# Attention on TensorE: the turn of a finished unit's output moved between the second group's masks and strips, its first values right behind the first strips

### Which function is being tuned?

```python
scores = jnp.einsum('bhtd,bhsd->bhts', q, k) * scale
scores = scores + bias[None]            # first attention: ALiBi, causal
attn = jax.nn.softmax(scores, axis=-1)
out = jnp.einsum('bhts,bhsd->bhtd', attn, v)
return jnp.einsum('btc,dc->btd', out, Wo)
...
mask = build_mask(t, ATTN_MODE, LOCAL_ATTN_CTX)   # second attention: causal, 32 back
scores = jnp.where(mask[None, None], scores, -jnp.inf)
```

### What was edited?

The function fill is split into masks and products. In a step the values of half 0 now follow the strips of half 0 directly; then come the masks of half 1, then the wait for the shared bank's reader and the turn, then the strips of half 1.

```diff
-            def fill(s, half):
+            def masks(s, half):
...
                 u, w = s, s - LEAD
...
                     for j in range(2):
                         pe.matmul(t_ps[:, j, cfg.t_at:cfg.t_at + cfg.mask_width], ident_bf[:, :], mask_t[:, :],
                                   start=True, stop=False, skip_group_check=True)
+
+            def products(s, half):
+
+
+                u, w = s, s - LEAD
+                if has(u):
+                    s_ps = ring[slot_of["s", u, half]]
+                if has(w):
+                    t_ps = ring[slot_of["t", w, half]]
                 for late in (1, 0):
...
             for s in steps:
                 t, w = s // 4, s - LEAD
-                fill(s, 0)
+                masks(s, 0)
+                products(s, 0)
+                if has(w - 1):
+                    probs_values(w - 1, 0)
+                masks(s, 1)
                 misc_read(s - 1)
                 if has(w - 2):
                     turn_output(w - 2)
-                if has(w - 1):
-                    probs_values(w - 1, 0)
-                fill(s, 1)
+                products(s, 1)
                 if has(w - 1):
                     probs_values(w - 1, 1)
                 if has(w - 2):
```

### What did one profiled run look like?

The page is one execution under the profiler, slowest core; times in us unless marked ns, Lnnn a source line. Parts: engine busy times, 40 slices in busy tenths (PEclk is TensorE's granted clock), DMA queues, the critical chain, the costliest instruction groups (busy, mean ns, idle before and its releaser), DMA issues. The chain is left out here.

```text
span 1485.0 us, 29326 instructions
## 1 busy us (share of the span) xinstructions
PE 1174.4 (79%) x10121; PEld 851.9 (57%) x10121; DVE 796.3 (54%) x2342; ACT 659.8 (44%) x1396; POOL 471.3 (32%) x623
## 2 busy tenths in 40 slices
PE   3899999967899999966878859999999511089991
PEld 2455555435688888755666735555555411089991
DVE  3566556523566676535666535555554322167773
ACT  2466666544555555313333324555554411055550
POOL 3423322014555555300000032322220145735551
PEclk9999999988899999987999968999999655589996
DMA  4633343104445544309900023233221001122216
GB/s 144 212 132 119 115 156 131 52 2 159 165 165 171 172 168 164 132 19 322 295 0 0 0 92 130 110 123 121 101 105 49 1 29 34 53 71 73 73 56 181
DMA packets 96919, 163.20 MB, mean 110 GB/s; under 512 B 10616, under 2 KB 69184, under 8 KB 90320
## 3 DMA queue, kind: packets, MB, share of 16 engines
q1 hardware_dynamic: 86608, 141.60, 28.2%
q0 software_dynamic: 8672, 19.07, 4.2%
q10 hardware_dynamic: 1504, 0.79, 0.2%
HBM read 81.88 MB, written 79.00 MB: 108 GB/s over the span
## 5 line engine op out<-in xcount | busy, mean ns | idle before, releaser
L384 DVE TENSOR_REDUCE a_seg_max<-a_ring 128x6 f32<-128x768 f32 (+1 forms) x256 | 219.4, 857 | 195.1 <-PE a_ring L521 195.0
L328 ACT ACTIVATE a_probs<-a_ring 128x768 f32<-128x768 f32 (+1 forms) x256 | 186.5, 729 | 189.1 <-PE a_ring L531 189.0
L265 POOL TENSOR_TENSOR a_qk_rows<-a_qk,a_qk_rows 128x256 fp32r<-128x256 f32 x64 | 45.4, 729 | 339.0 <-ACT a_qk_rows L301 339.0
L521 PE MATMUL a_ring<-a_strips 31*128 31x256 f32 x1024 | 133.8, 340 | 4.2 <-DMA a_strips<-strip_scratch 4.2
L531 PE MATMUL a_ring<-a_strips 32*128 32x256 f32 x1024 | 128.4, 328 | 0.0
L551 PE MATMUL a_o_ps<-a_probs,a_v_aug 128*32 128x128 f32 (+2 forms) x2048 | 126.1, 319 | 0.0
L521 PEld LDWEIGHTS a_ring<-a_strips 31*128 31x128 f32 x1024 | 79.4, 191 | 65.9 <-issue 60.3
L506 PE MATMUL a_ring<-a_mask_s,ident_bf 128*128 128x256 bf16 (+1 forms) x512 | 107.4, 293 | 0.2 <-ACT a_qk L296 0.2
L512 PE MATMUL a_ring<-a_mask_t,ident_bf 128*128 128x256 bf16 (+1 forms) x512 | 102.1, 281 | 4.6 <-DVE a_seg_max L384 2.7
L1828 POOL DMA_INDIRECT returned<-ffn_y_rows,ffn_back_index x78 | 74.7, 958 | 82.8 <-DVE ffn_y_rows L2015 70.6
L893 POOL DMA_INDIRECT moa_q_pick<-query_rows,moa_q_index x64 | 63.4, 991 | 95.2 <-issue 87.2
(11 more groups left out here) (335 smaller groups left out, 2930.2 us busy)
## 6 DMA issues: line engine op xcount, KB each, us to landing
a_strips<-strip_scratch SPq DMA_DIRECT2D x32, 1024.0 KB, 4.8
strip_scratch<-a_qk_rows SPq DMA_DIRECT2D x96, 256.0 KB, 2.8
slots<-blank SPq DMA_DIRECT2D x8, 2210.0 KB, 19.9
query_rows<-moa_q_rows SPq DMA_DIRECT2D x32, 512.0 KB
moa_masks<-mask_scratch SPq DMA_DIRECT2D x16, 1024.0 KB, 5.8
moa_band_in<-band_scratch SPq DMA_DIRECT2D x32, 192.0 KB, 3.0
ffn_slot_in<-slots SPq DMA_DIRECT2D x39, 130.0 KB, 2.2
band_scratch<-moa_band SPq DMA_DIRECT2D x16, 256.0 KB, 3.9
```

Source lines behind the costliest of these rows:

```text
L328: act.activation(probs[u % 2][:, lo:lo + 2, :], ring[slot_of["t", u, half]][:, :, cfg.t_at:cfg.t_at + W], ACT.Exp, scale=scale).then_inc(p ...
L384: dve.tensor_reduce(seg_max[:, lo:lo + 2, u % GROUPS, :], src, mybir.AxisListType.X, ALU.max, negate=True).then_inc(s_reduced, 1)
L521: mm = pe.matmul(s_ps[:, j, (1 - late) * SEQ:(2 - late) * SEQ], rows[:, 0, late * P:(late + 1) * P], rows[:, 1, :], start=False, stop=(lat ...
```

### How long did it take before?

| | |
|---|---|
| time, median of 3 (lowest to highest) | 1486.37 us (1484.54 to 1490.52) |
| the profiled execution: time, span | 1487.01 us, 1485.0 us |
| TensorE busy, share of the span | 1174.4 us, 79% |
| VectorE busy | 796.3 us, 54% |
| ScalarE busy | 659.8 us, 44% |
| TensorE busy from 160 to 200 us (first attention) | 37.90 of 40 us |
| TensorE busy from 1000 to 1040 us (second attention) | 37.79 of 40 us |
| granted clock in both stretches | 1.00 |

### What was predicted before the run?

TensorE, close to continuously fed in the first attention, was taken to set the step by its own order. 28.4 us of waiting gone less 23 us new gave 5, with small waits 7 us less: 1479 us, range 1468 to 1490.

### What happened to the run time?

New time over old: 0.991, so faster.

| | before | after |
|---|---|---|
| time, median of 12 runs each (lowest to highest) | 1490.57 us (1484.54 to 1494.68) | 1474.22 us (1471.39 to 1481.82) |
| the profiled execution: time, span | 1487.01 us, 1485.0 us | 1477.15 us, 1475.2 us |
| TensorE busy | 1174.4 us | 1181.5 us |

The ratio is 0.991 (95% interval 0.9894 to 0.9926): 0.009 x 1490.57, about 13 us faster, with 11 to 16 us inside the interval (the two medians lie 16 us apart).

A forecast was written before the change was run, and what follows sets the result against it.

The forecast's parts named there:

- the wait for the bank would go: In front of the turn, both attentions: all 28.4 us of waiting for reads of the shared bank goes, in two steps of four.
- the second group's later masks would then wait for the first reduction: Second group's later masks reuse the bank VectorE reduces; they wait in nearly every step, until 1.56 us after the strips' start.
- about 2.15 us from strips to strips: First attention: 1.56 + 0.23 + 0.37 us, against 1.92 in a step that did not wait; about 14 us over 64 steps.
- The 0.37 us from the turn to what follows it: The turn's time in the first attention's step, 192.67 - 192.30, used as the last term of the 2.15 us.
- The sum of 5 us: Both attentions: 28.4 us of waiting gone less 23 us of new waiting, as gain.
- a forecast of 7: Whole kernel: 7 us less, 1479 us; faster by over 0.5% had chance 0.46, within 0.5% 0.40.
- the 2 us added for small waits: Other steps: a little more gain than the 5 us where small waits go too, giving the forecast of 7 us less.
- The cost was put at 23 us: Masks' new wait: 0.2 us in 64 steps, about 14 us, in the first attention; 0.14 us, 9 us, in the second.
- The relief was put at the 28.4 us: Idle time in front of the turns in both attentions, all of it expected to go.
- The way to slower: VectorE's output rows right before its second reduction delay next step's masks by some 0.2 us, 25 us lost; slower 0.14.
- The 1502 us named for it: Kernel time if the output rows delay the masks in every one of 128 steps, 25 us lost.

### Why the direction was right and the gain about half of the measured one

The main cause: in the order before, the turn (the transpose of a finished output) came right behind the first score products (strips) of its step and waited there until ScalarE or VectorE had read the shared PSUM bank that it writes, which held TensorE up in three steps of four; behind the first values and the second group's masks that wait is covered. With everything changed but this wait, left in its old place, the kernel took 1490.44 us, 0.9995 of the kernel before; with the wait moved too it takes 0.991.

The sum, by median starts of TensorE's products in the traces, for the 58 steps (14.5 batches of four steps) of each attention that hold both kinds of scores; a first half of a step runs from the strips of its first group to those of its second:

- The bank's wait, gone. Over the shortest first half the four steps of a batch lasted 0.67, 0.26, 0 and 0.13 us more before the change in the first attention (2.59, 2.18, 1.92, 2.05), and 0.68, 0.35, 0 and 0.08 in the second: 2.17 us per batch of both, times 14.5 is 31 us.
- The reduction's wait, new. The second group's "t" masks, which reuse the bank that VectorE's first reduction of the step reads, follow the "s" masks after 0.55 us in place of 0.23 in the first attention; in the second, after 0.51 (0.60 in the step whose shared bank held the projection) in place of 0.25. That is 4 x 0.32 = 1.28 us and 1.13 us per batch, 14.5 x (1.28 + 1.13) = 35 us lost.
- The turn, cheaper. Between the strips and the values it put the values off by 0.37 us; between the masks and the strips it puts the strips off by 0.23 us (0.54 from masks to strips, where 0.31 is usual). 116 x 0.14 = 16 us gained.

31 - 35 + 16 is 12 us; the ratio of 0.991 says 13. By this sum the new wait costs about what the old one did, and the net gain is no larger than what the turn saves in its new place: without the cheaper turn nothing would be left, and without the covered bank nothing is left either, as the 1490.44 us show.

Point by point:

- That the wait for the bank would go: right. Idle time in front of the turn fell from 28.4 to 1.4 us. It had stood in three steps of four (0.67, 0.26 and 0.13 us in the first attention), not in two.
- That the second group's later masks would then wait for the first reduction in nearly every step: right, and it is the price of the change. With the reduction made 0.34 us later the changed kernel took 40 us more, 0.33 in every step, and the kernel before 13 us more.
- That the step would last about 2.15 us from strips to strips in the first attention: 2.10 was measured, in all four kinds. The 0.37 us from the turn to what follows it was carried over from the old place to the new one, where the strips follow after 0.31 us, so the cost was mis-sized.
- The sum of 5 us, rounded up to a forecast of 7: too small, by two terms, and the 2 us added for small waits had no row behind them. The cost was put at 23 us, from 64 steps of about 0.22 and 0.14 us (its 2.15 and 1.92 us differ by 0.23); it is 58 steps of 0.18 and 0.14 us, 19 us. The relief was put at the 28.4 us of idle time, where starts show 31 us: the idle time counts only what lies behind the modelled ends of the products before.
- The way to slower, the output's rows in front of the second reduction: did not happen, but narrowly. The reduction starts 0.54 us behind the second strips, before the change and after, and the second halves kept their lengths; in one step of the trace the last of the rows ends at 184.47 and the reduction starts at 184.43, so no time is left between them. The 1502 us named for it does not follow from its terms (1479 + 25 is 1504).

The turn itself did not have to move behind the masks. With only the values moved in front of it the kernel took 1459.84 us, 0.9789 of the kernel before: the turn then fills the time in which the masks would wait for the reduction, and the bank is read by the time the values are done.

The Trainium skill, in "TensorEngine Tiling (Array Packing)", Key Properties, says that a change of tiling mode drains TensorE. The traces are in line with it in one direction, though the type of the operands changes there too: from full-width masks to strips takes 0.31 us where masks to masks take 0.23. In the other no step without a change of mode is there to compare with: the turn (full width) and the values (32 columns) both follow the strips after 0.44 us. The old order goes from full width to tiles twice between the first and second strips (turn to values, masks to strips), the new one once (turn to strips).

The Trainium skill's "PSUM — Partial Sum Buffer", in the section PSUM bank collisions raise a hardware error, has the rule that accesses to PSUM be guarded with semaphores by bank and quadrant (by bank in its simple version) and not by address; no run here shows a collision.

### What carries over to other kernels?

A product that must wait for another engine's read is best put behind work that waits for nothing; but what stood behind it moves forward with the same step, and has a release of its own: look up when that comes before you count the wait as gained. Among several late releases, order the work by when each comes, and let the work that is free fill the time before the later one: here values, turn, masks (0.979 of the time before) beat values, masks, turn (0.991) with the same instructions.

For TensorE, read waits from start to start against the same step without the wait: after the change the idle time of its products put down to the reduction was 12.7 us, the starts show 35.

### What did the runs show of the hardware that was not expected?

One more reduction of 256 elements per partition lasted 0.42 us in the records but put the reduction behind it off by only 0.34 us (183.18 to 183.52 in that trace): the records of the two overlap by 0.08 us. And a turn of 128 x 256 cost TensorE 0.37 us of its sequence between strips and values, 0.23 us between masks and strips, and, in the kernel with only the values moved, 186.44 - 186.16 = 0.28 us between values and masks: its price differed with its neighbours. Whether their array shapes or their types make the difference is not shown.
